# Norms outside the layers on ScalarE, their chains over more slots, and four buffers for expert weights

### What is the reference?

```python
x = L0_attn_x                                   # (4, 512, 128) float32
x = x + ln(attn6(ln(x)))     # a norm, then six banded post-norm layers (16 heads, window 125, 512 wide GELU)
x = x + ln(mix(ln(x)))       # sigmoid(xr @ Wr.T) * (relu(xk @ Wk.T) ** 2 @ Wv.T)
x = x + ln(gated(ln(x)))     # causal attention, keys gated by a phase window, 16 heads
x = x + ln(experts(ln(x)))   # see below
# ln(x) = (x - mean) * rsqrt(var + 1e-5) over the last axis, no gain or shift

def experts(x):
    pooled = x.mean(axis=1)                     # one routing decision for each of the 4 batches
    probs = softmax(tanh(pooled @ W1 + b1) @ W2 + b2)      # 8 experts
    top_p, top_i = top_k(probs, 3)
    w = one_hot_sum(top_p / top_p.sum(), top_i)
    return x + sum(w[:, e] * (gelu(x @ Wa[e]) @ Wb[e]) for e in range(8))
```

### Which lines change?

The scaling of each outer norm goes from POOL (subtract the mean, multiply) to ACT (Identity with scale nrstd and bias -mean * nrstd), one slot after the statistics; POOL makes the bias and adds to the stream two slots after them. The slots of the norms, the mix and the router are moved accordingly, the causal units begin two slots later, and the output is stored two slots later. Expert weights have four buffers instead of two, and the loads of a batch's three experts are issued together, once its experts are chosen.

```diff
+EBUFS = 4
-CAUSAL0 = BASE + SLOTS * UNITS + 8
+CAUSAL0 = BASE + SLOTS * UNITS + 10
-MIX, MIXV = 6, 7
+MIX = 7
-EXPERT0 = ROUTE + 4
-ENDING = EXPERT0 + 2 * TOP + 2
+EXPERT0 = ROUTE + 5
+ENDING = EXPERT0 + 2 * TOP + 1
 # norm_slot(b, k), k = 0 to 8
-    return (SLOTS * b, SLOTS * b + 2, last, last + 2, last + 9, last + 11,
-            late + TAIL[1] + OUT + 2, late + TAIL[1] + OUT + 4, late + ENDING)[k]
+    return (SLOTS * b, SLOTS * b + 2, last, last + 3, last + MIX + 3, last + MIX + 6,
+            late + TAIL[1] + OUT + 1, late + TAIL[1] + OUT + 4, late + ENDING)[k]
-TOTAL = base(ALL - 1) + ENDING + 1
+TOTAL = base(ALL - 1) + ENDING + 3
 # PE, ACT and DVE: mix in, square and out at MIX, MIX + 1 and MIX + 2 (before MIX, MIX and MIX + 1);
 # the router's two products, scores, top and spread over ROUTE to ROUTE + 3 (before to ROUTE + 2)
...
 # ACT
+            def scale_norm(b, k):
+                n = N.n(b, k)
+                act.wait_ge(noffset_ready, n)
+                if k in (2, 4, 6, 8) and S.n(b, k) > 1:
+                    act.wait_ge(added, S.n(b, k) - 1)
+                for i in range(TILES):
+                    cut = slice(i * P, (i + 1) * P)
+                    z = act.activation(normed[:, cut] if k in (2, 4, 6, 8) else xres[:, b, cut], source(b, k)[:, cut],
+                                       ACT.Identity, bias=noffset[:, b, i:i + 1], scale=nrstd[:, b, i:i + 1])
+                z.then_inc(normed_ready, 1)
+                for b, k in norms_due(g, 1):
+                    scale_norm(b, k)
 # POOL
-            def norm(b, k):
+            def norm_root(b, k):
                 n = N.n(b, k)
                 pool.wait_ge(nmv_ready, n)
                 pool.tensor_scalar(nveps[:, b, :], nmv[:, b, :, 1], EPS, None, ALU.add).then_inc(nveps_ready, 1)
+                pool.tensor_scalar(nminus[:, b, :], nmv[:, b, :, 0], -1.0, None, ALU.mult).then_inc(nminus_ready, 1)
                 pool.wait_ge(nveps_ready, n)
                 pool.tensor_tensor(nrstd[:, b, :], nveps[:, b, :], minus_half[:, 0:TILES], ALU.pow
                                    ).then_inc(nrstd_ready, 1)
+                pool.wait_ge(nminus_ready, n)
                 pool.wait_ge(nrstd_ready, n)
-                for i in range(TILES):
-                    cut = slice(i * P, (i + 1) * P)
-                    z = pool.tensor_scalar(xres[:, b, cut] if odd else normed[:, cut], source(b, k)[:, cut],
-                                           nmv[:, b, i, 0:1], nrstd[:, b, i:i + 1], ALU.subtract, ALU.mult)
-                z.then_inc(normed_ready, 1)
+                pool.tensor_tensor(noffset[:, b, :], nminus[:, b, :], nrstd[:, b, :], ALU.mult
+                                   ).then_inc(noffset_ready, 1)
+
+            def norm_add(b, k):          # at norms_due(g, 2)
+                pool.wait_ge(normed_ready, N.n(b, k))
                 pool.tensor_tensor(stream[:, b, :], stream[:, b, :], normed[:, :], ALU.add).then_inc(added, 1)
 # SP
-                if n >= 2:
-                    sp.wait_ge(d_filled, D.n("eout", (n - 2) // TOP, (n - 2) % TOP))
-                else:
+                if n >= EBUFS:
+                    sp.wait_ge(d_filled, D.n("eout", (n - EBUFS) // TOP, (n - EBUFS) % TOP))
+                elif n >= 2:
                     sp.wait_ge(d_filled, D.n("ffn", UNITS - 1))
-                for b, r in experts_due(g, -2):
-                    load_expert(b, r)
+                for b in late_due(g, ROUTE + 3):
+                    sp.wait_ge(chosen_ready, b + 1)
+                    for r in range(TOP):
+                        load_expert(b, r)
```

More of the change, by code:

```diff
@@ L173, in norm_slot, with norms_due @@
     late = base(UNITS + b)
-    return (SLOTS * b, SLOTS * b + 2, last, last + 2, last + 9, last + 11,
-            late + TAIL[1] + OUT + 2, late + TAIL[1] + OUT + 4, late + ENDING)[k]
-def norms_due(g):
-    return [(b, k) for k in range(9) for b in range(BATCH) if norm_slot(b, k) == g]
+    return (SLOTS * b, SLOTS * b + 2, last, last + 3, last + MIX + 3, last + MIX + 6,
+            late + TAIL[1] + OUT + 1, late + TAIL[1] + OUT + 4, late + ENDING)[k]
+def norms_due(g, at=0):
+    return [(b, k) for k in range(9) for b in range(BATCH) if norm_slot(b, k) + at == g]
 def turns_due(g):
@@ L258, in whole_phase @@
             A.add("rows", b, k)
-        for b in after_due(g, MIX):
+        for b in after_due(g, MIX + 1):
             D.add("mixk", b)
             A.add("mixr", b)
-        for b in after_due(g, MIXV):
+        for b in after_due(g, MIX + 2):
             D.add("mixv", b)
@@ L265, in whole_phase @@
             A.add("router", b)
+        for b in late_due(g, ROUTE + 1):
             D.add("logits", b)
-        for b in late_due(g, ROUTE + 2):
+        for b in late_due(g, ROUTE + 3):
             D.add("spread", b)
@@ L299, in whole_phase @@
         wqk, wv, wo = sb("wqk", [P, 2, 2 * P]), sb("wv", [P, 2, P]), sb("wo", [P, 2, P])
-        w1, w2 = sb("w1", [P, 2, HIDDEN]), sb("w2", [P, 2, CHUNKS, P])
+        w1, w2 = sb("w1", [P, EBUFS, HIDDEN]), sb("w2", [P, EBUFS, CHUNKS, P])
         cols, rowt = sb("cols", [P, 2, COLS]), sb("rowt", [P, 2, 6, P])
@@ L323, in whole_phase @@
         nveps, nrstd = sb("nveps", [P, BATCH, TILES]), sb("nrstd", [P, BATCH, TILES])
+        nminus, noffset = sb("nminus", [P, BATCH, TILES]), sb("noffset", [P, BATCH, TILES])
         normed = sb("normed", [P, SEQ])
@@ L368, in whole_phase @@
         nrstd_ready, normed_ready, added = sem("nrstd_ready"), sem("normed_ready"), sem("added")
+        nminus_ready, noffset_ready = sem("nminus_ready"), sem("noffset_ready")
         past_ready, shifts_ready = sem("past_ready"), sem("shifts_ready")
@@ L385, in whole_phase @@
         share_ready, weighed = sem("share_ready"), sem("weighed")
-        e_loaded = [sem("e_loaded0"), sem("e_loaded1")]
+        e_loaded = [sem(f"e_loaded{n}") for n in range(EBUFS)]
         stored = sem("stored")
@@ L691, in route, with score_experts @@
                           ).then_inc(a_filled, 1)
+            def score_experts(b):
                 bank = d_ps[D.bank("logits", b)]
@@ L708, in expert_hidden @@
                 n = job(b, r)
-                pe.wait_ge(e_loaded[n % 2], 32 * (n // 2 + 1))
+                pe.wait_ge(e_loaded[n % EBUFS], 32 * (n // EBUFS + 1))
                 for f in range(CHUNKS):
@@ L712, in expert_hidden @@
                         pe.wait_ge(a_emptied, A.before("ehid", b, r, f))
-                    pe.matmul(a_ps[A.bank("ehid", b, r, f)][:, :], w1[:, n % 2, f * P:(f + 1) * P],
+                    pe.matmul(a_ps[A.bank("ehid", b, r, f)][:, :], w1[:, (n + 2) % EBUFS, f * P:(f + 1) * P],
                               state[:, b, 1:HEADED], start=True, stop=True).then_inc(a_filled, 1)
@@ L724, in expert_out @@
                         mm = pe.matmul(bank[:, i * P:(i + 1) * P], hid[:, n % 2, f, i * P:(i + 1) * P],
-                                       w2[:, n % 2, f, :], start=(f == 0 and i == 0), stop=(f == CHUNKS - 1),
+                                       w2[:, (n + 2) % EBUFS, f, :], start=(f == 0 and i == 0), stop=(f == CHUNKS - 1),
                                        skip_group_check=True)
@@ L777, in _ @@
                     route(b)
-                for b in late_due(g, ROUTE + 2):
+                for b in late_due(g, ROUTE + 1):
+                    score_experts(b)
+                for b in late_due(g, ROUTE + 3):
                     spread(b)
@@ L893, in route, with route_exp @@
                                scale=1.0 / SEQ).then_inc(a_emptied, 1)
+            def route_exp(b):
                 act.wait_ge(shifted, b + 1)
@@ L947, in _ @@
                     route(b)
+                for b in late_due(g, ROUTE + 1):
+                    route_exp(b)
                 for b, r in experts_due(g, 0):
@@ L1268, in _ @@
                     mix_in(b)
+                for b in after_due(g, MIX + 1):
                     mix_square(b)
-                for b in after_due(g, MIXV):
+                for b in after_due(g, MIX + 2):
                     mix_out(b)
-                for b in late_due(g, ROUTE):
+                for b in late_due(g, ROUTE + 1):
                     route_scores(b)
-                for b in late_due(g, ROUTE + 1):
+                for b in late_due(g, ROUTE + 2):
                     route_top(b)
-                for b in late_due(g, ROUTE + 2):
+                for b in late_due(g, ROUTE + 3):
                     weigh(b)
@@ L1332, in residue @@
                                    ).then_inc(xres_ready, 1)
-            def norm(b, k):
+            def norm_root(b, k):
                 n = N.n(b, k)
-                odd = k in (0, 1, 3, 5, 7)
                 pool.wait_ge(nmv_ready, n)
                 pool.tensor_scalar(nveps[:, b, :], nmv[:, b, :, 1], EPS, None, ALU.add).then_inc(nveps_ready, 1)
+                pool.tensor_scalar(nminus[:, b, :], nmv[:, b, :, 0], -1.0, None, ALU.mult).then_inc(nminus_ready, 1)
```

(39 more changed lines are left out.)

### Where does the old version spend its time?

The page is one execution under the profiler, slowest core; times in us unless marked ns, Lnnn a source line. Parts: engine busy times, 40 slices in busy tenths (PEclk is TensorE's granted clock), DMA queues, the critical chain, the costliest instruction groups (busy, mean ns, idle before and its releaser), DMA issues.

```text
span 1415.6 us, 46856 instructions
## 1 busy us (share of the span) xinstructions
PE 1074.2 (76%) x20080; PEld 735.6 (52%) x20080; DVE 807.0 (57%) x2451; ACT 730.9 (52%) x1280; POOL 503.4 (36%) x616
## 2 busy tenths in 40 slices
PE   1475989888988889879898989757586568686734
PEld 0254666666666666656666666545243335252513
DVE  2555667666666666666666667555766554531100
ACT  4043666666666666656666666534154354454420
POOL 7344333333333323223333333474653531304031
PEclk8577999999999999999999999887687789796967
DMA  5110212121212212212213212010100111101010
GB/s 161 46 34 25 48 49 48 48 82 48 48 48 77 53 48 49 77 51 48 48 48 82 48 48 48 10 46 2 45 4 16 33 53 40 40 16 39 16 38 23
DMA packets 72625, 64.78 MB, mean 46 GB/s; under 512 B 16226, under 2 KB 66914, under 8 KB 72418
## 3 DMA queue, kind: packets, MB, share of 16 engines
q1 hardware_dynamic: 72418, 61.78, 16.9%
HBM read 15.70 MB, written 1.05 MB: 12 GB/s over the span
## 4 chain that ended last, share of the span: by engine, by line
PE 43%; DVE 16%; POOL 13%; ACT 9%; issue 7%; SPq 6%; DMA 4%; POOLq 0%; ACTq 0%; DVEq 0%
PE s L526 5%; PE d L643 5%; DVE mx L983 4%; POOL xres L1347 4%; PE a L507 4%; PE a L713 4%; SPq L1467 4%; ACT probs L794 4%; PE d L724 3%; POOL normed L1347 3%; DMA qpack<-mrows 3%; PE a L426 3%; PE a L633 2%; POOL nrstd L1340 2%; PE d L426 2%
## 5 line engine op out<-in xcount | busy, mean ns | idle before, releaser
L794 ACT ACTIVATE probs<-a 128x443 f32<-128x443 f32 (+2 forms) x736 | 358.9, 539 | 302.3 <-PE a L507 298.4
L983 DVE TENSOR_REDUCE mx<-d 128x2 f32<-128x378 f32 (+1 forms) x768 | 346.8, 511 | 112.3 <-PE d L460 112.3
L526 PE MATMUL s<-probs,vals 128*32 128x189 f32 (+5 forms) x3968 | 194.1, 321 | 2.4 <-ACT probs L794 2.2
L526 PEld LDWEIGHTS s<-probs,vals 128*32 128x32 f32 x3968 | 122.6, 112 | 45.6 <-issue 11.3
L507 PE MATMUL a<-qpack,kpack 64*64 64x189 bf16 (+4 forms) x3968 | 142.5, 242 | 0.0
L426 PE MATMUL d<-band,identb 64*64 64x252 bf16 x1152 | 89.5, 301 | 57.0 <-DVE mx L983 45.7
L460 PE MATMUL d<-kpack,qpack 62*64 62x189 bf16 (+1 forms) x3072 | 128.0, 242 | 0.0
L980 DVE TENSOR_REDUCE mx<-d 128x1 f32<-128x512 f32 (+7 forms) x256 | 98.1, 448 | 50.6 <-PE d L475 50.5
L426 PE MATMUL a<-band,identb 64*64 64x252 bf16 x1152 | 84.3, 282 | 41.6 <-DMA qpack<-mrows 31.0
L1338 POOL TENSOR_SCALAR nveps<-nmv 128x4 f32<-128x4 f32 x36 | 8.3, 230 | 285.5 <-DVE nmv L1119 285.2
L658 PE MATMUL a<-ident,xres 128*128 128x128 f32 x64 | 17.4, 427 | 119.4 <-POOL xres L1347 86.0
(11 more groups left out here) (178 smaller groups left out, 2000.7 us busy)
## 6 DMA issues: line engine op xcount, KB each, us to landing
kpack<-kparts SPq DMA_DIRECT2D x168, 128.2 KB, 3.0
qpack<-qparts SPq DMA_DIRECT2D x168, 128.0 KB, 3.1
qpack<-mrows SPq DMA_DIRECT2D x224, 4.0 KB
w<-in_w SPq DMA_DIRECT2D x12, 256.0 KB, 3.9
w<-in_wa SPq DMA_DIRECT2D x12, 256.0 KB, 2.8
w<-in_wb SPq DMA_DIRECT2D x12, 256.0 KB, 3.5
rowt<-in_rowt SPq DMA_DIRECT2D x6, 384.0 KB, 3.4
stream<-in_x SPq DMA_DIRECT2D x4, 256.0 KB, 4.0
```

The source lines that it names most:

```text
L526: mm = pe.matmul(s_ps[32 * j:32 * j + 32, q0:q0 + w - skip], vals[:, u % 2, at:at + 32], probs[:, n % SETS, j, col + skip:col + w], start= ...
L794: act.activation(probs[:, n % SETS, j, 0:width], a_ps[A.bank("exp", u, v, b)][:, 0:width], ACT.Exp, scale=SCALE).then_inc(a_emptied, 1)
L983: red = dve.tensor_reduce(out[:, 2 * tb:2 * tb + 2], bank[:, 0:2 * width].rearrange("p (t k) -> p t k", k=width), AX.X, ALU.max)
```

### How long did it take before?

| what | value |
|---|---|
| profiled execution, its own time | 1417.63 us |
| its span | 1415.6 us |
| PE busy | 1074.2 us (76%) |
| DVE busy | 807.0 us (57%) |
| ACT busy | 730.9 us (52%) |
| POOL busy | 503.4 us (36%) |
| chain that ended last: PE, DVE, POOL, ACT | 43%, 16%, 13%, 9% of the span |
| smallest POOL operation of a norm (128x4, nveps) | 230 ns |
| from 150 to 870 us: PE busy, granted clock | 639.38 us of 720, 1.00 |
| from 1345 to 1416 us: PE busy, granted clock | 26.88 us of 71, 0.69 |

### What did the forecast say?

From about 880 us on, latency was taken to bound the kernel, with the norms outside the layers as large links of the chain of waits. Savings of 42 + 16 + 5 - 6 = 57 us, counted as 45, gave 1368 us, range 1342 to 1394.

### What happened to the run time?

New time over old: 0.954, so faster.

The changed kernel takes 1349.93 us (median of four runs, 1347.7 to 1353.16) where the kernel before takes 1415.16 us (now with a fourth run): ratio 0.954, 95% interval 0.9495 to 0.9586, so about 65 us less. The profiled execution took 1351.89 us, its span is 1350.1 us.

What follows compares the result with a forecast made beforehand.

Steps and rivals of the forecast that it cites:

- The late norms lie on the path: From about 880 us on, norms outside the layers are large links of the chain of waits, about 25 of 28.
- Moving the four operations of a norm to ScalarE saves 1.7 us: Per late norm: 3.13 us on POOL becomes 1.1 us on ACT, plus 0.35 us for a small operation and hand-over.
- 25 norms give 42 us: In the late part, about 25 norms on the path each save 1.7 us, 42 us together.
- The loads give 16 us: Four buffers let each batch's third expert load early, removing a 4 us wait; 16 us over four batches.
- The start costs 6 us: At the start ACT fills buffers until 17.23 us, so the first norms end 6 us later, a loss.
- The other three batches were to give back 5 us: The first norms of the other three batches gain some 5 us against the loss at the start.
- Wider spacing: Slots further apart let other work fill the waits but also come between; no size was given.
- the sum of 57 was cut to 45: Of 57 us, 45 were counted, since the chain would pass to softmax and matrix work where norms no longer hold it.
- The way to the other side: ACT, waiting in order for each norm's offset, holds back exponentials and PE's banks: 1440 us; chance of slower 0.03.

### Why was the prediction right in its direction and low in its size?

The forecast was 1368 us, range 1342 to 1394. Measured is 1349.93 us, near the range's lower end.

The main cause of the 65 us is the scaling of the late norms on ScalarE, one slot behind their statistics, over the wider slots. Neither the engine nor the slots do it alone. With the slots of before and the scaling in the slot of the statistics the kernel took 1416.29 us, 23 more than with the four buffers alone (1393.07). With the scaling put back on GpSimd and all else kept it took 1385.23. With the changed kernel's scaling moved into the slot of the statistics and nothing else touched it took 1407.7, 58 us more than 1349.93. The times of the parts, the four buffers in all of them:

| | slots of before | slots of the change |
|---|---|---|
| GpSimd scales | 1393.07 (same slot) | 1385.23 (one slot later) |
| ScalarE scales, same slot | 1416.29 | 1407.7 |
| ScalarE scales, one slot later | 1374.18 | 1349.93 |

Taken one after another from 1412.73 us, the four buffers give 20 us, the move to ScalarE one slot later 19 and the wider distances 24. Taken away alone from the changed kernel, the buffers cost 10 us, ScalarE 35, the one slot for the scaling 58 and all the spacing 66. So the parts are no separate terms: each is worth more or less by what else is there.

Between the two profiled spans, 65.5 us apart, PE is busy 16.0 us less (1058.2 against 1074.2) and idle 49.5 us less (291.9 against 341.4).

Point by point:

- **The late norms lie on the path and bound that part: it held.** All of the gain came after 872 us; the layers between 38 and 872 us changed by 2 us. In the chain of waits of the late part (from 1000 us on) the scaling went from 60 us to 19.
- **Moving the four operations of a norm to ScalarE saves 1.7 us (3.13 less 1.1 for the set and 0.35 for one more small operation): mis-sized.** The last norm has nothing else beside it. The timeline of before, then of after:

```profile
1400.41 0.38 DVE L1119 BATCH_NORM_AGGREGATE nmv<-nstats 128x2 f32<-128x6 f32 x4
...
1402.34 3.13 POOL L1347 TENSOR_SCALAR normed<-xres,nmv,nrstd 128x128 f32<-128x128 f32 x4
```

```profile
1335.42 0.38 DVE L1144 BATCH_NORM_AGGREGATE nmv<-nstats 128x2 f32<-128x6 f32 x4
...
1337.80 1.65 ACT L890 ACTIVATE normed<-xres,noffset,nrstd 128x128 f32<-128x128 f32 x4 [10.62 <-POOL noffset L1370]
```

  From the end of the aggregation to the end of the scaling it took 4.68 us before and 3.65 after: 1.0 us saved. The set takes 1.65 us where 1.1 was forecast, since an operation takes 478 ns, not the 275 drawn as a line through exponentials of 256 and 512 columns, which have no operand for each partition. The Trainium skill, "ScalarE: Activation LUTs", section "What ACT_TABLE_LOAD costs", gives 280 ns plus 0.833 ns a column for an ACTIVATE with one pointer operand, 93 ns more for each further one, and an overlap of 93 ns back to back. With scale and bias as pointers that is an estimate of 480 ns for one and 1.64 us for four, and the trace agrees with 478 ns and 1.65 us.
- **25 norms give 42 us: the total was near, the working behind it not.** With all else of the change kept, ScalarE against GpSimd gave 35 to 38 us, after the start had cost its 6.7, so 42 to 45 in the late part. 25 times 1.0 is only 25. The rest can come from norms that do not stand alone. Added up over all 28 late norms, the time from the end of the aggregation to the end of the scaling is 148.8 us before, 156.9 with GpSimd scaling in the slots of the change, and 108.6 in the changed kernel: between the last two 1.7 us a norm. In the longest of them GpSimd did other jobs before it came to the scaling: one norm took 11.5 us before (statistics at 948.58, scaled at 960.07), and none takes more than 4.9 after. How much of this lies on the path was not separated. Faster products have no part in it: PE is busy 1058.8 us with the scaling on GpSimd and 1058.2 in the changed kernel. And the nearness is in part luck. On the slots of before the same move, one slot behind the statistics, gave 19 us, where the forecast's terms for it (42 + 5 - 6) make 41.
- **The loads give 16 us (4 us for the third expert of each batch, which waited for a buffer): right in kind, over and under in size.** Alone the four buffers gave 20, as the last step of the change 10 to 12. In the last batch the wait of 4.11 us had 1.8 us of slower products behind it, which the forecast did not count.
- **The start costs 6 us, since ScalarE is filling buffers: it held.** The first attention product begins 6.7 us later. The other three batches were to give back 5 us; the whole stretch from 38 to 872 us gave 1.9.
- **Wider spacing was given no term, and the sum of 57 was cut to 45, since the chain would pass to softmax and matrix work: this is the step that failed.** Measured is 65. The chain did pass to other work: PE's waits for the exponentials grew from 21.7 us (11.2, 8.3 and 2.2 at the three lines that wait for them) to 51.0 (23.7, 12.8 and 14.5). But PE's wait for the scaled rows fell by 49.3 us (86.0 to 36.7) and that for the experts' weights by 12.6 (17.6 to 5.0). The wider distances give 24 us of the gain, from 1374.18 to 1349.93. And PE's own work ran faster, for which the forecast had no term either: 16.0 us less busy time, 10.6 of which the four buffers give alone. For the stage from the last product of batch 1 to that of batch 2 (window, its us, busy us of PE, PEld, DVE, ACT and POOL with their instructions, granted clock, DMA share, GB/s), before and after:

```profile
1269.30:1340.30 71.00, 51.97 (x522) 28.82 (x520) 11.37 (x51) 33.58 (x61) 15.70 (x20) 0.76 0.09 27
```

```profile
1229.20:1284.70 55.50, 43.16 (x492) 25.50 (x491) 10.05 (x47) 34.35 (x69) 7.46 (x14) 0.94 0.11 34
```

  PE is busy 43.16 us instead of 51.97, with a granted clock of 0.94 instead of 0.76: 8.8 of the 15.5 us between the two windows. A part of the 8.8 is 30 instructions fewer in the window. The products with expert weights are nearly the same in number (120 and 122) and show the faster work alone, 22.63 us instead of 27.07:

```profile
1269.30:1340.30 71.00, 27.07 (x120) 17.15 (x120) 0.76 0.09 27
```

```profile
1229.20:1284.70 55.50, 22.63 (x122) 15.24 (x120) 0.94 0.11 34
```

  Of the clock's two levels, 1.2 and 2.4 GHz, the upper was granted more often, where PE sat idle 12.3 us of the stage instead of 19.0.
- **The way to the other side was named rightly and did not happen here.** It was that ScalarE, waiting in order for each norm's offset, holds back the exponentials and PE's banks, for 1440 us. In the slot of the statistics exactly this happens: ACT idled 160.6 us ahead of the scaling with the slots of before and 159.8 with those of the change (74.5 in the changed kernel), for 1416.29 and 1407.7 us. The one slot in between keeps most of it away. The forecast named the danger and did not see that the line `norms_due(g, 1)` in the diff is the guard against it. The Trainium skill, "Perfetto Trace Analysis", section "Tensor Engine Instruction (MATMUL, LD_WEIGHTS)", says that ACT, DVE and GpSimd take their instructions strictly in order; the trace agrees: with the scaling in the slot of the statistics ACT stood idle for 9.39 us, to 975.58, waiting for that job's offset, though the scores for the exponential behind it lay ready from 967.81.

### What carries over to other kernels?

When work moves to an engine with an in-order queue that others wait on, place it behind other ready work of that engine, far enough that its input is there. Here the same move was a loss of 23 us in the slot of its producer and a gain of 19 us one slot later, with the slots of before. Price an operation by a row with the same kinds of operands, not by its column count alone. Where a wait of TensorE goes, count the slower products behind it too. And where a change moves work and slots at once, do not price them as separate terms: all the spacing together gave 8 us with the scaling on GpSimd and 66 with it on ScalarE.

### What did the runs show of the hardware that was not expected?

An Identity on ScalarE of 128x128 from SBUF, with per-partition scale and bias, takes 478 ns, four in a row 1.65 us; on GpSimd, subtract and multiply of the same tile take 792 ns and 3.13 us. It brought no table loads: ACT had 77 of them before and 72 after, 1283 ns each. After a wait of 4.11 us for a load, eight products of TensorE took 5.40 us instead of 3.60, at a granted clock of 0.69 instead of 1.00. `pow` on GpSimd takes 1.04 us for 128x4, more than one scaling of 128x128 there (792 ns).
